# Late heads' queries split by GpSimd, two last expert pairs as rows, zero products left out

### What is the reference?

```python
# x: (8, 56, 256) f32; ctx: (8, 1500, 128); everything is f32
x = layernorm(x + linear_attention(x))
q = x @ Wq                     # 16 heads of 128
k, v = ctx @ Wk, ctx @ Wv      # 8 heads of 128, each shared by two query heads
x = layernorm(x + softmax(q @ k.T / sqrt(128)) @ v @ Wo)
w, ids = grouped_topk(sigmoid(x @ gate_w))          # 6 of 64 experts
y = sum over chosen e: w[e] * (silu(x @ w_gate[e]) * (x @ w_up[e])) @ w_down[e]
x = layernorm(x + y + shared_expert(x))
```

### What was edited?

For heads 6 to 15 ScalarE copies the queries from PSUM to `x_sb` in SBUF, as f32, in two places by turns; GpSimd casts them to the high half and subtracts to get the low half; TensorE's refill waits for the copy. VectorE has no part in it, but its first `add_pair`, which writes `x_sb`, waits for all the low halves. The four products of zeros and their wait are left out. At the end, pair 29 is the last to be combined in transposed form, ahead of the last `down`; pairs 30 and 31 are added as rows, and the sum's copies to SBUF stand ahead of the halves of those two pairs.

```diff
 
+        def late_query(h):
+
+            return x_sb[:].rearrange("p j c -> p (j c)")[:, 512 * (h % 2):512 * (h % 2) + B * N]
+
         def M(half, h, n=1):
...
             nc.gpsimd.memset(PL[:, :, SK:SKP], 0.0).then_inc(p_pad, 1)
+            for h in range(FIRST_HEADS, QH):
+                hi, lo = (Qt[:, s].rearrange("p b (h t) -> p b h t", h=QH)[:, :, h, :] for s in range(2))
+                both = late_query(h).rearrange("p (b t) -> p b t", t=N)
+                pool.wait_ge(q_copied, h - FIRST_HEADS + 1)
+                nc.gpsimd.tensor_copy(hi, both).then_inc(q_high, 1)
+                pool.wait_ge(q_high, h - FIRST_HEADS + 1)
+                nc.gpsimd.tensor_tensor(lo, both, hi, ALU.subtract).then_inc(q_low, 1)
             pool.wait_ge(q_filled, LATE_HEADS)
...
                 else:
-                    pe.wait_ge(q_low, k - 1)
+                    pe.wait_ge(q_copied, k - 1)
                 multiply_x1(ps[:, 6 + h % 2], h).then_inc(q_filled, 1)
...
             weigh_part(0)
-            pe.wait_ge(masked, TILES)
-            stay_warm(2, 4)
             weigh_part(1)
...
                 pe.wait_ge(dT_dma[g % 2], 16 * (g // 2 + 1))
-                final = n == PAIRS - 2
+                final = n == PAIRS - 3
                 for c in range(CC):
...
             combine(PAIRS - 4)
+            combine(PAIRS - 3)
             down(STEPS - 1)
-            combine(PAIRS - 3)
-            combine(PAIRS - 2)
 
...
                                      start=(j % 2 == 0 and c == 0), stop=False, skip_group_check=True)
-            pe.wait_ge(o_high, GP * NG)
-            pe.wait_ge(o_low, GP * NG)
             pe.wait_ge(dT_dma[(NG - 1) % 2], 16 * ((NG - 1) // 2 + 1))
-            for j in range(NT):
-                for hl in range(2):
-                    last = nc.tensor.matmul(ps[:, j // 2, C * (j % 2):C * (j % 2 + 1)], dispT[:, (NG - 1) % 2, j, GP - 1, :],
-                                            o_hl[:, (PAIRS - 1) % 4, hl, :], start=False, stop=(hl == 1), skip_group_check=True)
-                if j % 2:
-                    last.then_inc(yb_filled, 1)
+            for n in (PAIRS - 2, PAIRS - 1):
+                pe.wait_ge(o_high, n + 1)
+                pe.wait_ge(o_low, n + 1)
+                for j in range(NT):
+                    for hl in range(2):
+                        last = nc.tensor.matmul(ps[:, j // 2, C * (j % 2):C * (j % 2 + 1)], dispT[:, (NG - 1) % 2, j, n % GP, :],
+                                                o_hl[:, n % 4, hl, :], start=False, stop=(n == PAIRS - 1 and hl == 1),
+                                                skip_group_check=True)
+                    if n == PAIRS - 1 and j % 2:
+                        last.then_inc(yb_filled, 1)
 
...
                     act.wait_ge(q_filled, h - FIRST_HEADS + 1)
-                    high_query(h, ps[:, 6 + h % 2]).then_inc(q_high, 1)
+                    act.wait_ge(ln_out, NT)
+                    if h - FIRST_HEADS >= 2:
+                        act.wait_ge(q_low, h - FIRST_HEADS - 1)
+                    nc.scalar.copy(late_query(h), ps[:, 6 + h % 2, 0:B * N]).then_inc(q_copied, 1)
                 if job_end(n) is not None:
...
                     move_rows(k // 2 + 1, (k // 2 + 1) % 2, k % 2)
+            act.wait_ge(y_filled, 2)
+            nc.scalar.copy(yT_sb[:, 0, :], ps[:, 5, :]).then_inc(y_copied_a, 1)
             high_rows(PAIRS - 2)
             high_rows(PAIRS - 1)
-            act.wait_ge(y_filled, 2)
-            nc.scalar.copy(yT_sb[:, 0, :], ps[:, 5, :]).then_inc(y_copied_a, 1)
             load_table(5, ACT.Sqrt)
...
                 dve.wait_ge(proj_done, 2 * i + half + 1)
+                dve.wait_ge(q_low, LATE_HEADS)
                 if half:
...
                     low_half_of_p(n - 2)
-                for h in heads_at_step(n):
-                    dve.wait_ge(q_high, h - FIRST_HEADS + 1)
-                    low_query(h, ps[:, 6 + h % 2]).then_inc(q_low, 1)
             normaliser(TILES - 1)
...
             copy_hidden(STEPS - 1)
+            dve.wait_ge(y_filled, 2)
+            nc.vector.tensor_copy(yT_sb[:, 1, :], ps[:, 6, :]).then_inc(y_copied, 1)
             low_rows(PAIRS - 2)
             low_rows(PAIRS - 1)
-            dve.wait_ge(y_filled, 2)
-            nc.vector.tensor_copy(yT_sb[:, 1, :], ps[:, 6, :]).then_inc(y_copied, 1)
             for i in range(2):
                 dve.wait_ge(yb_filled, i + 1)
```

More of the change, by code:

```diff
@@ L346, in decoder_kernel @@
         cT_trans, cT_copied = sem("cT_trans"), sem("cT_copied")
-        q_filled, q_high, q_low = sem("q_filled"), sem("q_high"), sem("q_low")
+        q_filled, q_copied, q_high, q_low = (sem(n) for n in ("q_filled", "q_copied", "q_high", "q_low"))
         out_dma = [sem("out_dma0"), sem("out_dma1")]
```

### What does the profiler show before the change?

How to read it: one execution, slowest core, us unless ns; L and a number is a source line. 1 busy time by engine, 2 the same in 40 slices (tenths; PEclk the granted TensorE clock), 3 DMA queues, 4 the chain that set the end, 5 groups by cost and what they waited for, 6 DMA issues and landing times.

```text
span 441.5 us, 7508 instructions
## 1 busy us (share of the span) xinstructions
PE 411.5 (93%) x2776; PEld 242.0 (55%) x2776; DVE 331.9 (75%) x640; ACT 274.3 (62%) x358; POOL 65.8 (15%) x92
## 2 busy tenths in 40 slices
PE   7999999798999899999999899999998999999991
PEld 4688644244445454455555446555785666666651
DVE  4598769999969778979978988979768654554334
ACT  4546649879868658879769788867725222233333
POOL 3251710004104104104113101000301000000000
PEclk9999999999999999999999999999999999999998
DMA  8965636999999999999999999989998999999441
GB/s 249 381 167 111 151 79 128 184 186 196 210 183 208 164 191 198 219 201 213 196 198 194 160 196 206 190 141 204 161 273 213 263 235 258 255 256 253 64 50 42
DMA packets 239468, 84.20 MB, mean 191 GB/s; under 512 B 199176, under 2 KB 238920, under 8 KB 239176
## 3 DMA queue, kind: packets, MB, share of 16 engines
q1 hardware_dynamic: 239194, 83.49, 94.6%
q10 hardware_dynamic: 238, 0.23, 0.1%
HBM read 33.83 MB, written 0.46 MB: 78 GB/s over the span
## 4 chain that ended last, share of the span: by engine, by line
PE 54%; DVE 18%; SPq 12%; DMA 8%; ACT 3%; issue 3%; POOL 0%; DVEq 0%; ACTq 0%
PE ps L884 8%; DMA ra<-ra 7%; SPq L446 6%; DVE ra L1582 6%; SPq L438 6%; PE ps L1141 6%; PE ps L1100 5%; DVE ra L1555 5%; PE ps L1069 4%; PE ps L946 3%; PE ps L848 3%; PE ps L1127 3%; PE ps L850 3%; PE ps L849 3%; PE ps L896 2%
## 5 line engine op out<-in xcount | busy, mean ns | idle before, releaser
L1582 DVE SCALAR_TENSOR_TENSOR ra<-ra,rr 128x1500 f16<-128x1500 f32 x56 | 99.6, 1778 | 15.2 <-DMA ra<-ra 14.4
L884 PE MATMUL ps<-ra,c 128*128 128x448 f16 x504 | 103.2, 352 | 3.0 <-DMA ra<-ra 2.7
L1287 ACT ACTIVATE ra<-ra,rr 128x1500 f16<-128x1500 f32 x56 | 86.1, 1538 | 25.2 <-issue 25.2
L1555 DVE CUSTOM_DVE_ANT_0 ra<-ps,rb 128x1500 f32<-128x1500 f32 x56 | 96.3, 1720 | 6.9 <-PE ps L850 5.1
L1278 ACT ACTIVATE ra<-ra,nm 128x1500 f32<-128x1500 f32 x56 | 86.5, 1545 | 18.1 <-DVE nm L1555 18.1
L884 PEld LDWEIGHTS ps<-ra,c 128*128 128x128 f16 x504 | 48.2, 98 | 48.1 <-issue 3.1
L848 PE MATMUL ps<-rb,rc 128*128 128x500 f16 x168 | 62.9, 375 | 5.7 <-ACT rb L1258 2.9
L850 PE MATMUL ps<-rb,rc 128*128 128x500 f16 x168 | 62.7, 374 | 0.0
L849 PE MATMUL ps<-rb,rc 128*128 128x500 f16 x168 | 62.7, 373 | 0.0
L557 POOL CAST c<-rb 128x512 f16<-128x512 f32 x24 | 14.6, 610 | 144.1 <-DVE ra L1582 119.7
L848 PEld LDWEIGHTS ps<-rb,rc 128*128 128x128 f16 x168 | 16.3, 97 | 24.5 <-ACT rb L1258 4.2
(11 more groups left out here) (214 smaller groups left out, 551.6 us busy)
## 6 DMA issues: line engine op xcount, KB each, us to landing
ra<-in_L_ffn_w_gate SPq DMA_DIRECT2D x6, 768.0 KB, 5.5
ra<-in_L_ffn_w_up SPq DMA_DIRECT2D x6, 768.0 KB, 7.7
ra<-in_L_ffn_w_down SPq DMA_DIRECT2D x6, 768.0 KB, 10.3
rb<-in_ctx SPq DMA_DIRECT2D x16, 256.0 KB
ra<-in_L_xattn_Wq SPq DMA_DIRECT2D x1, 2048.0 KB, 10.9
ra<-in_L_xattn_Wo SPq DMA_DIRECT2D x1, 2048.0 KB, 18.6
ra<-ra SPq DMA_TRANSPOSE x123, 4.3
rb<-in_ctx SPq DMA_DIRECT2D x8, 192.0 KB
```

What stands on the lines that cost most here:

```text
L884: last = nc.tensor.matmul(o, c16[:, (g // 2) % 4, ch, t, :], PT[:, ph, t, cols], start=(t == 0 and ch == 0 and ph == 0), stop=(t == KT - 1 ...
L1287: nc.scalar.activation(PH[:, m % 2, 0:SK], sc[:, m % 3, :], ACT.Copy, scale=rr[:, m % 3:m % 3 + 1]).then_inc(p_high, 1)
L1555: nc.vector.tensor_tensor_reduce(out=sc[:, n % 3, :].rearrange("p (k s) -> p k s", s=KB), in0=ps[:, NB * (n % 2):NB * (n % 2 + 1), 0:KB], ...
L1582: nc.vector.scalar_tensor_tensor(PL[:, m % 2, 0:SK], sc[:, m % 3, :], rr[:, m % 3:m % 3 + 1], PH[:, m % 2, 0:SK], ALU.mult, ALU.subtract). ...
```

### What were the times without the change?

| | |
|---|---|
| time, median of 3 runs | 442.49 us (441.86 to 442.83) |
| the profiled execution: its own time, its span | 443.25 us, 441.5 us |
| mean granted TensorE clock | 0.996 of full speed |
| busy: PE, DVE, ACT, POOL | 93%, 75%, 62%, 15% |
| chain of waits: PE, DVE, the DMA queue's engine, DMA | 54%, 18%, 12%, 8% |

### What did the forecast say?

Three places, each with its own limit: VectorE at the loop's start, products of zeros within the last batch's weighing, and the chain at the end. Gains of 1.5, 0.7 and 0.7 us sum to 2.9 us: 439.6 us, between 437.9 and 442.0.

### Did it help?

The kernel needs nearly the same time, 0.34% less.

| | before | after |
|---|---|---|
| time, median of 11 runs each, same chip | 442.49 us (441.30 to 443.41) | 440.79 us (439.70 to 441.87) |
| ratio, with its 95% interval | | 0.9966 (0.9951 to 0.9980) |
| the profiled execution: its own time, its span | 443.25, 441.5 us | 441.87, 440.1 us |

The interval makes it 0.9 to 2.2 us faster, about 1.5 us. The forecast was 2.9 us.

What follows compares the result with a forecast made beforehand.

Steps and rivals of the forecast that it cites:

- Products of zeros: At the last batch: without them the next part of the weighing, norm and routing move up, about 0.7 us.
- The end: At the kernel's end: one combine moves ahead, another becomes row products, the copy runs beside the down product; gain 0.7 us.
- Late queries: At the loop's start: VectorE freed of low halves, seventh mask about 1.6 us earlier, most of it lasting: 1.5 us.
- slower kernel: At loop start: GpSimd takes some 2.3 us a head, seventh tile's score waits some 5 us: about 444 us; chance 0.08.

### Why was the prediction right in two terms and wrong in the third?

The time lay inside the forecast range, 437.9 to 442.0 us, and the direction was right. The gain was about half of the 2.9 us forecast: 1.5 us (0.9 to 2.2).

**The main cause.** The gain comes from the last batch and from the end of the kernel: in the traces 0.6 us and 0.8 us, and with these two parts alone the kernel took 0.9977 of before (0.9955 to 0.9999). The change of the late queries brought nothing that could be measured: alone, 1.0012 of before (0.9991 to 1.0032). GpSimd's subtraction takes back on VectorE what the change had freed there.

**Products of zeros: right.** The forecast was 0.7 us, on the ground that the next part of the weighing started 0.86 us after them. From the last mask of the loop to the last tile's transposes after the second norm the kernel before took 26.66 us and the changed one 26.07. No wait of TensorE for a transpose shows there in the trace (306 to 333 us), and the granted clock stayed at 1.00 (308 to 336 us), as supposed.

**The end: right.** The forecast was 0.7 us, because the copy of the sum to SBUF (0.70 us) would run beside the last down product. From the first combine of this stretch to the last sum it went from 5.74 to 4.90 us; from the second norm to the end of the span the kernel gained 0.79 us.

**Late queries: the step that failed.** The forecast was 1.5 us, from a seventh mask about 1.6 us earlier; of GpSimd it said that it needs 1.55 us a head and is "otherwise idle there". The price was right for an undisturbed head: 0.56 us for the cast and 1.04 for the subtraction. What failed is treating GpSimd as an engine beside VectorE. Where a subtraction ran, VectorE's product of 128 single numbers took 0.66 to 0.74 us where it takes 0.16; next to the cast that followed, the low half of the softmax weights took 2.14 where it takes 1.78; where that low half ran first, a subtraction took 2.39 us. VectorE lost 1.8 us in the fourth and fifth tiles, where the chain ran on it. The lead over the kernel before, 1.08 us at the fourth mask, was 0.6 us at the seventh and 0.5 at the fourteenth; in a second profiled execution of the changed kernel none of it was left at the seventh, where TensorE ran in part at a lower clock. In the mean a head took GpSimd 2.0 us (0.70 for the cast, 1.31 for the subtraction), some three fifths of the way from the forecast's 1.55 us to the 2.3 us with which it reckoned for a slower kernel. The tenth low half came 23.8 us after the first mask, where the forecast had 22.4, and TensorE waited 2.5 us for it.

With the subtraction replaced by a fill of zeros, all else of the change being left in, both VectorE operations were back at their old durations, the lead at the seventh mask was 1.98 us, and the kernel took 439.03 us where the changed kernel on the same chip took 441.29 (0.9908 of the kernel before, 0.9872 to 0.9944, against 0.9967, 0.9943 to 0.9991). That is the test of the cause. The two seventh masks lie 1.37 us apart, less than the 2.26 us between the medians; six executions that range from 436.5 to 440.5 us do not tell these two sizes apart.

The Trainium skill, "SBUF — State Buffer", sections "Who interferes with whom" and "Summary: rules for kernel authors", states that a VectorE instruction with two SBUF inputs contends with a GpSimd instruction that reads SBUF, that the one to issue second is blocked until the first is done, and that a GpSimd instruction that only writes is no hindrance. The traces agree: the two VectorE operations that stretched read SBUF twice, and the mask, which reads PSUM and SBUF, kept its 1.72 us. With ScalarE writing the high halves straight from PSUM and GpSimd only filling the low ones with zeros, a fill that began at 68.30 us kept its 0.47 us in the midst of a low half of the weights (from 67.92 us) that kept its 1.77. Of the subtraction and the small product the later one waited, and so did a subtraction behind a low half; a low half and a cast that are recorded as starting within 0.01 us of each other (73.88 and 73.89 us) leave their order open, and there the low half took 0.36 us longer.

**The rival explanation that fell.** After the first traces it seemed that the loop, which waits for transposes all along, might swallow any lead at its start. With TensorE held up by 2.1 us ahead of the first score the kernel took 1.0072 of before (1.0044 to 1.0100), 1.9 to 4.4 us more, so a delay at the entry does reach the end. That a lead of the first tiles reaches it too is seen in the kernels without the subtraction or without any low halves of the late queries, which by the medians were 2.26 and 1.06 us faster than the same kernels with them.

**What stays open.** Whether the half microsecond of lead that two of the three traces with the whole change of the late queries have at the fourteenth mask reaches the end. The stretch from the first to the last mask came out between 245.9 and 249.0 us in the eight traces, 1 us apart for two kernels with the same loop, and the runs of the late queries alone allow from 0.4 us faster to 1.4 us slower.

### What carries over to other kernels?

Work moved from VectorE to GpSimd leaves VectorE free only where their instructions do not block each other; look at what runs on VectorE at that time and how many of its inputs lie in SBUF, and count a wait on either engine for what is left of the other's instruction: in the changed kernel up to 0.58 us behind a subtraction of 1.04, and 1.46 us of a cast behind a low half of 1.77. The sign of it in a trace is one instruction in two lengths: a tiny one that takes as long as the other engine's has left. Where a loop's length scatters by a microsecond from run to run, compare the starts of its first tiles, which here agreed to 0.02 us between runs up to the sixth, and change one part of a bundle at a time.

### What did the runs show of the hardware?

A wait of TensorE can cost more than its length. The changed kernel waited 2.5 us for the tenth low half in both of its profiled executions. In the second of them the score that followed ran in part at the lower of the clock's two levels, 1.2 GHz. Its timeline on TensorE (start us, us):

```profile
80.66 0.39 PE L859 MATMUL ps<-rb,rc 128*128 128x500 f16 x1 [2.51 <-POOL rc L608]
80.88 0.37 PE L860 MATMUL ps<-rb,rc 128*128 128x500 f16 x1
...
82.52 0.62 PE L859 MATMUL ps<-rb,rc 128*128 128x500 f16 x1
82.94 0.62 PE L860 MATMUL ps<-rb,rc 128*128 128x500 f16 x1
```

A product began every 0.21 us, then every 0.42 us. The busy times by stretch of that execution (window, length, busy us and count of PE, PEld, DVE, ACT and POOL, granted clock, DMA share, GB/s):

```profile
80.60:84.50 3.90, 3.84 (x11) 1.48 (x12) 3.18 (x6) 2.99 (x3) 0.47 (x2) 0.59 1.01 187
```

And the same score in the first execution:

```profile
81.50:85.40 3.90, 3.84 (x18) 1.68 (x18) 3.83 (x6) 3.00 (x3) 0.46 (x2) 1.00 1.00 187
```

With the clock at 0.59 in the mean the seventh mask waited 0.68 us for TensorE and came 27.26 us after the first; with 1.00 it started 0.04 us behind VectorE's own low half, at 26.64. The rest of the lead was gone. In the kernel without low halves of the late queries TensorE waited 1.97 us ahead of the transposes at 100.60 us, the granted clock from 100 to 104 us was 0.59, and the lead fell from 1.87 us at the eleventh mask to 0.55 at the fourteenth; in the one without the subtraction the wait at that place was 1.68 us, the clock stayed at 1.00 and the lead at 1.86. The same low clock came near the start of the first profiled execution after the change: TensorE waited 1.60 us for x, the granted clock from 8.0 to 12.1 us was 0.58, where the kernel before had 1.00, and the loop was entered 1.1 us later. That part of the kernel isn't touched by the change, so those 1.1 us are no effect of it.
